# In the attention stage of a two-layer kernel, TensorE makes the next head's pieces before the probability-value products instead of after them

## The chip, the cores and the metric

One core of a Trainium2 chip runs the whole program. The metric is device time in microseconds (us), from launch to finish. TensorE is called PE below, VectorE DVE, ScalarE ACT and GpSimd POOL, as in the profile; SP is SyncE, which issues the transfers here.

## The reference

Two layers work on 1024 tokens of width 256: each adds (mixer output) x silu(mixture output) to x. The change is in the mixer of the first layer, softmax attention with 16 heads of width 128:

```python
q = einsum('bse,ehd->bshd', xn, wq)       # k and v likewise; xn is the layer norm of x
qn = rms_norm(q, q_scale)                 # kn likewise
scores = einsum('bqhd,bkhd->bhqk', qn, kn)
attn = softmax(scores, axis=-1)
out = einsum('bhqk,bkhd->bqhd', attn, v)
s = einsum('bqhd,hde->bqe', out, wo)
```

The other stages (two mixtures of experts, a gated linear attention with its feed-forward part, projections) are as they were.

## The kernel before

Engines are programmed separately, each with its own fixed order of instructions, and they wait for each other by counting semaphores. Every fp32 operand of a large product is split into a high and a low fp16 part, so that a product is three matmuls (high x high, high x low, low x high). ACT writes the high part (an ACTIVATE with Copy), DVE then writes the low part (a SCALAR_TENSOR_TENSOR that subtracts the high part from the PSUM value).

`attention0` goes over the heads t = 0 to 15. A head has eight steps, m = 0 to 7, one for each 128 queries. One step on PE (`head`, L998 to L1010) is:

- `scores` for the tile two ahead, six matmuls of 512 columns (L966 to L970);
- `tile`, twice (called T0 and T1 below): eight transposes of the exponentials of tile m into two PSUM banks (L981). ACT writes their high parts to `a_pT` (L1065), DVE the low parts (L1134);
- `values`: two key blocks of a product of an earlier group of probabilities with V, six matmuls (L992 to L994), which accumulate in bank 6. The fourth piece ends a product: DVE multiplies it (L1150, `finished`), and the next product may start when that is done (`of_ready`);
- `side`: pieces made for a coming head. There are ten of them: four of Q and K (L952 to L954, called qk), two of V (v, same lines), and four that transpose the normalised Q and K (turn, L939). ACT and DVE empty them too (L1034, L1035, L1046, L1041; L1121, L1116).

Which side pieces fall in which step, and which piece of values, is written out in tables. Pieces of T0, T1 and side share a ring of three PSUM banks, taken in the order in which they are made, so a piece needs the bank of the piece three places before it. `wait_bank` waits for the low part of that one by DVE, or, for qk, for its high part by ACT:

```python
SIDE = [("qk", 0), ("qk", 1), ("qk", 2), ("qk", 3), ("v", 0), ("v", 1),
        ("turn", 0, 0), ("turn", 1, 0), ("turn", 0, 1), ("turn", 1, 1)]
MADE = {0: (1, (3,)), 1: (1, (4,)), 2: (1, (5,)), 3: (1, (6, 7)), 4: (1, (8, 9)),
        5: (2, (0,)), 6: (2, (1,)), 7: (2, (2,))}
VALUES = {4: (0, 0, 0), 5: (0, 0, 1), 6: (0, 0, 2), 7: (0, 0, 3), 0: (1, 1, 0), ...}
S_BANK, O_BANK, RING = 0, 6, (4, 5, 7)
```

So in step 3 of a head the ring is used by T0, T1, side 6, side 7, and in step 4 by T0, T1, side 8, side 9. In the other steps it is T0, T1 and one side piece. Head 15 and later parts of head 14 have no side pieces; head 0 has no values in its steps 0 to 3.

ACT's order in step m is: the exponentials of tile m + 1 (L1057), the high parts of T0 and T1, those of the side pieces, and in steps 0 and 4 a copy of a finished output. DVE's order is: `finished` in steps 0 and 4, the maxima of tile m + 2 (L1128), in steps 3 and 7 `inverse` (a TENSOR_SCALAR, L1141, and a RECIPROCAL, L1143), the low parts of T0 and T1, the low parts of the side pieces, and in steps 1 and 7 the sums of squares of a coming head (L1101, L1104).

POOL waits for those sums, computes the normalisation (L890), applies it (L893), and then splits the weights of a head further on with three instructions (L707, L709, L711). It does the splitting in the heads up to 12.

Of the kernel before, what the change touches and what calls it, by code (L numbers as in the profile page):

```python
# [724 lines left out]
def attention0(nc, env, w):  # L725
# [17 lines left out]
    def fixed(t):  # L743
        return isinstance(t, int)

    def coming(t, ahead):

        return not fixed(t) or t + ahead < H
# [37 lines left out]
    def low_count(t, unit):  # L786
        made = units(t)
        return first_low(t) + lows(made[:made.index(unit) + 1])

    def bank_of(r, unit):  # L790
        place = units(r).index(unit) if r < 0 else len(FIRST) + ALL * r + units(r).index(unit)
        return psum[:, RING[place % len(RING)], :]

    with ExitStack() as local:
# [41 lines left out]
        def sides_at(t, m):  # L836
            ahead, sides = MADE[m]
            return [("side", ahead, s) for s in sides] if coming(t, ahead) else []

        with nc.Block() as block:  # L840
# [68 lines left out]
            def _(pe):  # L909
                def wait_bank(t, unit):  # L910

                    mine, place = units(t), units(t).index(unit)
                    if place >= len(RING):
                        user = mine[place - len(RING)]
                        high, low = first_unit(t) + place - len(RING) + 1, first_low(t) + lows(mine[:place - len(RING) + 1])
                    else:
                        if fixed(t) and t < 0:
                            return
                        past = units(t - 1)
                        at = len(past) + place - len(RING)  # L920
                        user, high, low = past[at], first_unit(t) + place - len(RING) + 1, first_low(t) - lows(past[at + 1:])
                    if has_low(user):
                        pe.wait_ge(low_done, low)
                    else:
                        pe.wait_ge(high_done, high)

                def side(t, unit, r):
                    _, ahead, s = unit
                    if r < 0:
                        u, b = ahead, ahead % 2  # L930
                    else:
                        u, b = t + ahead, (r + ahead) % 2
                    kind, out = SIDE[s][0], bank_of(r, unit)
                    wait_bank(t, unit)
                    if kind == "turn":
                        _, j, half = SIDE[s]
                        pe.wait_ge(qkn_ready, 2 * u + half + 1)
                        for k in range(4):
                            last = pe.transpose(out[:, k * P:(k + 1) * P], qk[:, 4 * half + k, j, :], ident[:, :])  # L939
                    else:  # L940
                        if s == 0:
                            pe.wait_ge(w_ready, u + 1)
                        g = SIDE[s][1]
                        tiles, j0, j1 = (2, 0, 2) if kind == "qk" else (4, 2, 3)
                        cols = (j1 - j0) * HD
                        for k in range(tiles):
                            n = g * tiles + k
                            dst = out[:, k * cols:(k + 1) * cols]
                            for c in range(DC):
                                xh, xl = (x[:, c, n * P:(n + 1) * P] for x in (xT_h, xT_l))  # L950
                                wh, wl = (x[b][:, c, j0:j1, :].rearrange("p j d -> p (j d)") for x in (w_h, w_l))
                                pe.matmul(dst, xh, wh, start=(c == 0), stop=False)  # L952
                                pe.matmul(dst, xh, wl, start=False, stop=False)  # L953
                                last = pe.matmul(dst, xl, wh, start=False, stop=(c == DC - 1))  # L954
                    last.then_inc(made, 1)

                def scores(t, m, b, turned):
                    if m == 0:
                        pe.wait_ge(low_done, turned)
                    if not (fixed(t) and t == 0 and m < 2):  # L960
                        pe.wait_ge(exp_ready, QT * t + m - 1)
                    qh, ql = (x[b][:, 0, m * P:(m + 1) * P] for x in (qkT_h, qkT_l))
                    bank = S_BANK + 2 * (m % 2)
                    kh, kl = ([x[b][:, 1, f * HALF:(f + 1) * HALF] for f in range(2)] for x in (qkT_h, qkT_l))
                    for f in range(2):
                        pe.matmul(psum[:, bank + f, :], qh, kh[f], start=True, stop=False)  # L966
                    for f in range(2):
                        pe.matmul(psum[:, bank + f, :], qh, kl[f], start=False, stop=False)  # L968
                    for f in range(2):
                        last = pe.matmul(psum[:, bank + f, :], ql, kh[f], start=False, stop=True)  # L970
                    last.then_inc(s_ready, 1)

                def tile(t, m, h, r):

                    unit = ("tile", m, h)
                    if h == 0:
                        pe.wait_ge(exp_ready, QT * t + m + 1)
                    wait_bank(t, unit)
                    out = bank_of(r, unit)
                    for k in range(4):  # L980
                        last = pe.transpose(out[:, k * P:(k + 1) * P], ex[m % 2][:, (4 * h + k) * P:(4 * h + k + 1) * P], ident[:, :])  # L981
                    last.then_inc(made, 1)

                def values(t, g, piece, r):
                    if piece == 0:
                        pe.wait_ge(low_done, low_count(t, ("tile", 4 * g + 3, 1)))
                        if not (fixed(t) and t == 0 and g == 0):
                            pe.wait_ge(of_ready, 2 * t + g)
                    out, vh, vl = psum[:, O_BANK, :], v_h[r % VB], v_l[r % VB]
                    for k in (2 * piece, 2 * piece + 1):  # L990
                        ph, pl = (pT[g][:, part, k, :] for part in range(2))
                        pe.matmul(out, vh[:, k, :], ph, start=(k == 0), stop=False)  # L992
                        pe.matmul(out, vh[:, k, :], pl, start=False, stop=False)  # L993
                        last = pe.matmul(out, vl[:, k, :], ph, start=False, stop=(k == KT - 1))  # L994
                    if piece == 3:
                        last.then_inc(pv_ready, 1)

                def head(t, r):  # L998
                    for m in range(QT):
                        if m < QT - 2:  # L1000
                            scores(t, m + 2, r % 2, None)
                        elif coming(t, 1):
                            scores(t + 1, m + 2 - QT, (r + 1) % 2, low_count(t, ("side", 1, NS - 1)))
                        for h in range(2):
                            tile(t, m, h, r)
                        ago, g, piece = VALUES[m]
                        if not (fixed(t) and t < ago):
                            values(t - ago, g, piece, r - ago)
                        for unit in sides_at(t, m):
                            side(t, unit, r)  # L1010

                for unit in FIRST:
                    side(-1, unit, -1)
                scores(0, 0, 0, lows(FIRST))
                scores(0, 1, 0, None)
                heads(pe, head)
                for piece in range(4):
                    values(H - 1, 1, piece, H - 1)
# [1264 lines left out]
```

## Time and profile before

| | |
|---|---|
| median of 3 runs | 1379.82 us (1379.44 to 1382.01) |
| profiled execution | 1379.82 us, span of the core's instructions 1377.8 us |
| mean granted TensorE clock | 0.94 of full speed |
| PE matmul busy | 1231.5 us, 89% of the span |
| DVE, ACT, POOL busy | 65%, 50%, 28% |

The attention stage lies between 160 and 800 us of the span. A step there takes PE some 4.8 us and a head 38.4 us. In a timeline row the first number is the start in the span, the second the duration of the row (all of its instructions, if there are several: "x4"), and a bracket at the end gives idle time of the engine before it and what ended it. Durations of matmuls include the draining of the array and overlap, so the distance between two starts tells what a group costs PE.

### The profile page before, as it was taken

The page shows a single profiled execution, that of the slowest core. Times are in us where ns is not written, and L with a number is a line of the kernel's source. Part 1 is how long each engine was busy: PE and PEld are TensorE (multiplying, and loading weights), DVE is VectorE, ACT ScalarE, POOL GpSimd, SP SyncE. Part 2 cuts the span into 40 slices and gives each one's busy share as a digit, 9 for nine tenths or more (in the row PEclk, how much of TensorE's full clock was granted, in tenths as well). Part 3 has the DMA queues.
Part 4 walks back from the last instruction along what each step waited for, and adds up shares of the span by engine and source line. Part 5 has one row for each costly group of instructions (what it writes and reads, how often), then busy time and mean ns, then how long its engine had stood idle before and what let it go on. Part 6 is the DMA issues. An engine that isn't in the chain of part 4 may idle for free. (4 is left out here: it accounts for less than half of the span.)

```text
span 1377.8 us, 23219 instructions
## 1 busy us (share of the span) xinstructions
PE 1231.5 (89%) x7946; PEld 756.1 (55%) x7946; DVE 894.3 (65%) x1468; ACT 688.5 (50%) x1345; POOL 391.9 (28%) x253
## 2 busy tenths in 40 slices
PE   6867889999999989999999967976687999999997
PEld 4455766666666656666666556432234544444443
DVE  4976267777877867778778614479744435555554
ACT  3453366676666656766667512350055324444443
POOL 3712153223323332233222000324341013333332
PEclk9955999999999999999999988789888999999999
DMA  4351001110111111101100021030000043444441
GB/s 146 92 152 57 24 1 28 28 28 9 28 28 28 26 24 28 25 13 28 28 17 17 16 69 31 8 117 0 0 1 0 1 119 114 126 114 122 118 118 53
DMA packets 88096, 68.30 MB, mean 50 GB/s; under 512 B 24464, under 2 KB 79232, under 8 KB 88000
## 3 DMA queue, kind: packets, MB, share of 16 engines
q1 hardware_dynamic: 88000, 67.05, 18.2%
q8 instruction: 57, 0.93, 0.4%
q14 instruction: 39, 0.32, 0.2%
HBM read 65.65 MB, written 1.38 MB: 49 GB/s over the span
## 5 line engine op out<-in xcount | busy, mean ns | idle before, releaser
L1128 DVE TENSOR_REDUCE a_nmax<-psum 128x1 f32<-128x1024 f32 x128 | 156.1, 1219 | 89.3 <-PE psum L970 89.0
L1134 DVE SCALAR_TENSOR_TENSOR a_pT<-psum,a_pT 128x512 f16<-128x512 f32 x256 | 164.3, 683 | 17.4 <-ACT a_pT L1065 15.3
L890 POOL TENSOR_TENSOR a_rnorm<-a_ss,a_power 128x8 f32<-128x8 f32 x32 | 58.4, 1824 | 392.0 <-DVE a_ss L1104 392.0
L2144 POOL TENSOR_TENSOR e_sg<-e_sg,e_cb 128x512 f32<-128x512 f32 x64 | 82.1, 1283 | 242.1 <-ACT e_sg L2092 242.1
L1065 ACT ACTIVATE a_pT<-psum 128x512 f16<-128x512 f32 x256 | 139.6, 604 | 12.6 <-PE psum L981 11.9
L1057 ACT ACTIVATE a_ex<-psum,a_nmax 128x1024 f32<-128x1024 f32 x128 | 142.8, 1116 | 4.7 <-issue 4.5
L981 PEld LDWEIGHTS psum<-ident,a_ex 128*128 128x128 f32 x1024 | 120.4, 141 | 25.1 <-issue 0.7
L981 PE MATMUL psum<-ident,a_ex 128*128 128x128 f32 x1024 | 133.4, 273 | 0.0
L952 PE MATMUL psum<-a_wh,xT_h 128*128 128x128 f16 (+1 forms) x512 | 115.1, 247 | 1.2 <-PEq L578 1.2
L953 PE MATMUL psum<-a_wl,xT_h 128*128 128x128 f16 (+1 forms) x512 | 115.1, 248 | 0.0
L954 PE MATMUL psum<-a_wh,xT_l 128*128 128x128 f16 (+1 forms) x512 | 115.0, 247 | 0.0
L2100 ACT ACTIVATE e_hh<-e_hf 128x512 f16<-128x512 f32 x64 | 40.3, 630 | 143.5 <-DVE e_hf L2169 143.5
L992 PE MATMUL psum<-a_pT,a_vh 128*128 128x512 f16 x256 | 97.0, 379 | 7.0 <-DVE a_of L1150 6.2
L2015 PE MATMUL psum<-xT_h,e_guh 128*128 128x512 f16 x256 | 97.0, 379 | 0.4 <-DVE e_hf L2169 0.4
L994 PE MATMUL psum<-a_pT,a_vl 128*128 128x512 f16 x256 | 97.3, 380 | 0.0
L993 PE MATMUL psum<-a_pT,a_vh 128*128 128x512 f16 x256 | 97.1, 379 | 0.0
L2017 PE MATMUL psum<-xT_h,e_gul 128*128 128x512 f16 x256 | 97.0, 379 | 0.0
L2016 PE MATMUL psum<-xT_l,e_guh 128*128 128x512 f16 x256 | 97.0, 379 | 0.0
L1034 ACT ACTIVATE sq<-psum 128x512 f32<-128x512 f32 x64 | 38.3, 599 | 95.1 <-PE psum L954 95.1
L966 PE MATMUL psum<-a_qkTh 128*128 128x512 f16 x256 | 76.6, 381 | 2.5 <-issue 1.3
L2169 DVE SCALAR_TENSOR_TENSOR e_hf<-psum,e_sg 128x512 f32<-128x512 f32 x64 | 43.8, 685 | 51.5 <-POOL e_sg L2144 51.5
L968 PE MATMUL psum<-a_qkTl,a_qkTh 128*128 128x512 f16 x256 | 76.6, 381 | 0.0
(352 smaller groups left out, 2807.9 us busy)
## 6 DMA issues: line engine op xcount, KB each, us to landing
e_cb<-comb_by_expert SPq DMA_DIRECT2D x64, 256.0 KB, 3.8
a_rb<-row_scales SPq DMA_DIRECT2D x32, 256.0 KB, 4.7
wf<-in_L_ffn_W_gate SPq DMA_DIRECT2D x32, 128.0 KB, 2.3
wf<-in_L_ffn_W_up SPq DMA_DIRECT2D x32, 128.0 KB, 2.4
wf<-in_L_ffn_W_down SPq DMA_DIRECT2D x32, 128.0 KB, 2.9
e_guf<-in_L_ffn_wg SPq DMA_DIRECT2D x32, 128.0 KB, 2.2
e_guf<-in_L_ffn_wu SPq DMA_DIRECT2D x32, 128.0 KB, 2.3
e_dnf<-in_L_ffn_wd SPq DMA_DIRECT2D x32, 128.0 KB, 2.1
```

What stands on the lines that cost most here:

```text
L952: pe.matmul(dst, xh, wh, start=(c == 0), stop=False)
L953: pe.matmul(dst, xh, wl, start=False, stop=False)
L954: last = pe.matmul(dst, xl, wh, start=False, stop=(c == DC - 1))
L981: last = pe.transpose(out[:, k * P:(k + 1) * P], ex[m % 2][:, (4 * h + k) * P:(4 * h + k + 1) * P], ident[:, :])
L992: pe.matmul(out, vh[:, k, :], ph, start=(k == 0), stop=False)
L993: pe.matmul(out, vh[:, k, :], pl, start=False, stop=False)
L994: last = pe.matmul(out, vl[:, k, :], ph, start=False, stop=(k == KT - 1))
L1057: act.activation(ex[m % 2][:, :], score_banks(m), ACT.Exp, bias=nmax[:, m % 2:m % 2 + 1], accum_out=total[g][:, k:k + 1]).then_inc(exp_rea ...
L1065: act.activation(pT[g][:, 0, 4 * h:4 * h + 4, (m % 4) * P:(m % 4 + 1) * P], bank_of(r, unit).rearrange("p (k q) -> p k q", k=4), ACT.Copy, ...
L1128: dve.tensor_reduce(nmax[:, k:k + 1], score_banks(m), AX.X, ALU.max, negate=True).then_inc(max_ready, 1)
L1134: dve.scalar_tensor_tensor(low, bank_of(r, unit).rearrange("p (k q) -> p k q", k=4), PROB, high, ALU.mult, ALU.subtract).then_inc(low_done, 1)
L2015: pe.matmul(out, wh, xT_h[:, c, cols], start=(c == 0), stop=False)
```

## The change

In PE's `head`, the loop over the side pieces of a step stands ahead of the call of `values` instead of behind it. The same instructions are issued, with the same waits; no other engine's order is touched, nor a transfer.

```diff
                         for h in range(2):
                             tile(t, m, h, r)
+                        for unit in sides_at(t, m):
+                            side(t, unit, r)
                         ago, g, piece = VALUES[m]
                         if not (fixed(t) and t < ago):
                             values(t - ago, g, piece, r - ago)
-                        for unit in sides_at(t, m):
-                            side(t, unit, r)
```

## Rows read from the trace of the kernel before

**Rows 1.** Busy time in one stretch of the attention: PE, PEld, DVE, ACT, POOL, clock, DMA.
```profile
320.00:360.00 40.00, 39.39 (x285) 26.98 (x284) 31.56 (x45) 26.33 (x50) 12.04 (x7) 1.00 0.10 24
```

**Rows 2.** Timeline of PE, steps 3 and 4 of head 4.
```profile
350.35 0.59 PE L966 MATMUL psum<-a_qkTh 128*128 128x512 f16 x2
...
351.65 1.04 PE L981 MATMUL psum<-ident,a_ex 128*128 128x128 f32 x8
352.52 0.38 PE L992 MATMUL psum<-a_pT,a_vh 128*128 128x512 f16 x1
...
353.81 0.60 PE L939 MATMUL psum<-ident,qk 128*128 128x128 f32 x4
354.94 0.66 PE L939 MATMUL psum<-ident,qk 128*128 128x128 f32 x4 [0.52 <-DVE a_pT L1134]
355.43 0.59 PE L966 MATMUL psum<-a_qkTh 128*128 128x512 f16 x2
...
359.14 1.04 PE L939 MATMUL psum<-ident,qk 128*128 128x128 f32 x8
360.01 0.59 PE L966 MATMUL psum<-a_qkTh 128*128 128x512 f16 x2
```

**Rows 3.** Waits of PE from 234 to 765 us: total, times, longest.
```profile
PE psum L939 <- DVE a_pT L1134: 6.1, 12, 0.6
```

**Rows 4.** Timeline of DVE in the same head, steps 1 to 4.
```profile
346.46 0.69 DVE L1121 SCALAR_TENSOR_TENSOR a_vl<-psum,a_vh 128x512 f16<-128x512 f32 x1 [1.00 <-ACT a_vh L1046]
...
351.98 1.21 DVE L1128 TENSOR_REDUCE a_nmax<-psum 128x1 f32<-128x1024 f32 x1
353.11 0.95 DVE L1141 TENSOR_SCALAR a_scaled<-a_total 128x4 f32<-128x4 f32 x1
...
354.19 1.29 DVE L1134 SCALAR_TENSOR_TENSOR a_pT<-psum,a_pT 128x512 f16<-128x512 f32 x2
...
358.75 1.28 DVE L1134 SCALAR_TENSOR_TENSOR a_pT<-psum,a_pT 128x512 f16<-128x512 f32 x2
```

**Rows 5.** Timeline of POOL in the same head.
```profile
348.56 2.07 POOL L890 TENSOR_TENSOR a_rnorm<-a_ss,a_power 128x8 f32<-128x8 f32 x1 [8.12 <-DVE a_ss L1104]
...
352.56 1.47 POOL L707 TENSOR_TENSOR a_wh<-a_wf,a_lifts 128x768 f16<-128x768 f32 x1
354.11 1.47 POOL L709 TENSOR_TENSOR a_wf<-a_wf,a_lifts 128x768 f32<-128x768 f32 x1
```

**Rows 6.** Timeline of DVE, step 3 of head 13, where POOL splits no weights.
```profile
705.33 0.16 DVE L1141 TENSOR_SCALAR a_scaled<-a_total 128x4 f32<-128x4 f32 x1
...
705.63 0.69 DVE L1134 SCALAR_TENSOR_TENSOR a_pT<-psum,a_pT 128x512 f16<-128x512 f32 x1
```

**Rows 7.** Timeline of PE: starts of steps 3, 4 and 5 of head 13.
```profile
702.57 0.59 PE L966 MATMUL psum<-a_qkTh 128*128 128x512 f16 x2
...
706.91 0.59 PE L966 MATMUL psum<-a_qkTh 128*128 128x512 f16 x2
...
711.71 0.59 PE L966 MATMUL psum<-a_qkTh 128*128 128x512 f16 x2
```

**Rows 8.** Timeline of PE in head 0, step 3, which has no values.
```profile
200.26 0.66 PE L939 MATMUL psum<-ident,qk 128*128 128x128 f32 x4 [2.35 <-DVE a_pT L1134]
```

**Rows 9.** Stretches with or behind single waits of PE; columns as in rows 1.
```profile
200.00:205.00 5.00, 4.74 (x20) 3.08 (x21) 3.61 (x6) 2.58 (x5) 2.58 (x2) 0.66 0.05 0
...
785.22:790.72 5.50, 3.62 (x17) 1.69 (x18) 1.60 (x3) 0.63 (x1) 0.00 (x0) 1.00 0.11 15
...
950.41:955.34 4.93, 2.85 (x8) 1.07 (x8) 4.89 (x3) 0.20 (x1) 2.03 (x1) 1.00 0.00 0
963.39:968.89 5.50, 3.36 (x4) 1.32 (x5) 5.46 (x3) 0.00 (x0) 2.08 (x1) 0.70 0.00 0
970.06:975.56 5.50, 3.51 (x5) 1.28 (x6) 5.47 (x3) 0.00 (x0) 1.93 (x1) 0.71 0.00 0
1015.28:1020.09 4.81, 2.76 (x12) 1.09 (x12) 4.74 (x3) 4.10 (x7) 2.69 (x2) 1.00 0.00 0
```

## The prediction

> **What bounds the kernel now.** I read the windows view over the attention stage first: in an ordinary 40 us PE is busy 39.39 us at the full clock, while DVE and ACT have 8 and 14 us free [rows 1]. So PE sets the pace, its order is fixed, and whatever makes it wait is paid in full. Then the timeline of PE. The reader is to see there what a step is made of. With step 3 of head 4 starting at 350.35 [rows 2]: scores until 351.65 (1.30 us), T0 and T1 until 352.52 (0.87), values until 353.81 (1.29), side 6 for some 0.44, side 7 from 354.94 to 355.43 (0.49). The step takes 5.08 us, and the next one, until 360.01, 4.58. A step 3 without a wait takes 4.34 us: head 13 shows it, 702.57 to 706.91 [rows 7]. Third, the list of waits: between 234 and 765 us side 7 waits 12 times, once in each of heads 1 to 12, for DVE's low part of T0 (L1134), 6.1 us in all [rows 3]. That is the ring: side 7 takes the bank of T0 of its own step, and side 9 does the same in step 4. All other pieces take a bank that was made a step earlier.
>
> **What the change moves.** No instruction is added or removed. In a step with one side piece, values (1.29 us) moves from ahead of it to behind it. The distance between that piece and the user of its bank in the step before is unchanged, since one call of values lies between them in either order, and the order of T0 and T1 is the same. These steps cost nothing more; the work that covers their bank waits is the rest of the step (3.5 us). What changes there is that ACT and DVE get the side piece 1.29 us earlier.
>
> In steps 3 and 4 it is different. Between T0 and side 7 (or T0 and side 9) values was the cover, and it goes. PE now reaches side 7 at 0.44 + 0.87 + 1.30 = 2.61 us into the step, instead of 3.90.
>
> *Step 4, side 9.* When is T0's low part there? DVE does the maxima first. They can start when the scores end. I have a bound from below, 1.30 us into the step, and one from above, 1.63 (351.98 in step 3, where DVE came late [rows 2, 4]); I take 1.49, midway. From the maxima's start to the next DVE instruction is 1.13 us (351.98 to 353.11), a low part is half of the pair's 1.29, 0.65, and from the low part's end (354.84) to side 7's start (354.94) some 0.09 us [rows 2, 4]. So side 9 starts at 1.49 + 1.13 + 0.65 + 0.09 = 3.36 us, takes 0.49, and values 1.29: the step lasts 5.14 us instead of 4.58, **+0.56**. (The 4.58 hold 0.24 us in which values waited for `finished`; with values last this wait is covered.) The bounds of the maxima's start make it +0.37 to +0.70.
>
> *Step 3, side 7.* Here `inverse` stands between the maxima and the low part, and its cost depends on POOL. In head 13 the TENSOR_SCALAR takes 0.16 us, in head 4 0.95, on four numbers per partition in both [rows 4, 6]. In head 4 it ends at 354.06, when POOL's L707 has ended at 352.56 + 1.47 = 354.03, and slips in before L709 at 354.11 [rows 5]. So a TENSOR_SCALAR that comes while POOL is inside one of these instructions waits until that one ends. The Trainium skill, "SBUF — State Buffer", section "Who interferes with whom", has the rule: DVE and GpSimd share a port pair that one of them holds for its whole instruction; the 0.16 against 0.95 agrees.
>
> Now POOL moves. Its work begins with the sums of squares of step 1, which DVE does behind the low part of side 4 at 346.46; DVE stood idle for 1.00 us before that, until ACT had emptied side 4 [rows 4]. Side 4 is 1.29 us earlier now, so L890 starts at 347.27 instead of 348.56, L707 at 351.27 (until 352.74) and L709 at 352.82 (until 354.29) [rows 5]. The maxima don't move, because the scores of step 3 don't, so the TENSOR_SCALAR comes at 350.35 + 1.49 + 1.13 = 352.97, just inside L709, and waits until 354.29. Before, side 7 started 0.91 us after POOL's instruction ended (354.03 to 354.94); now that gives 355.20. Then 0.49 and values 1.29: step 4 starts at 356.98, against 355.43. **+1.55**. This is what I take. The other bound: if it slips in between L707 and L709, the low part starts 0.30 us after the TENSOR_SCALAR (705.33 to 705.63 [rows 6]), side 7 at 1.49 + 1.13 + 0.30 + 0.65 + 0.09 = 3.66 us, and the step lasts 5.44 us, +0.36. Only 0.15 us divides the two.
>
> *The sum of waits.* Heads 1 to 12: 12 x (1.55 + 0.56) = 25.3 us. Heads 13 and 14 have no splitting: step 3 lasts 5.44 against 4.34, step 4 5.14 against 4.80 [rows 7], 2 x 1.44 = 2.9. Head 0 has no values in step 3; step 4 gives 0.6. Head 15 has no side pieces. Together 28.8 us.
>
> *The clock.* PE now stands idle before side 7 from 353.12 (352.52 + 0.60) to 355.20, 2.08 us. In head 0, where step 3 already runs without values, side 7 waited 2.35 us [rows 8], and the granted clock of the stretch behind it is 0.66: half speed for part of it, 5.00 x 0.34 = 1.7 us lost [rows 9]. Of the waits nearest to 2.08 (stretch less PE busy), those of 2.14 and 1.99 us were followed by a fall to half speed (0.70 and 0.71, 1.6 us lost), those of 2.08 and 2.05 weren't, nor was one of 1.88 [rows 9]. Two of the four nearest fell, so I let the clock fall in 6 of 12 heads, at 1.7 us: 10.2 us. The bounds are none and all twelve (20.4). The shorter waits, 0.6 us before side 9 and 0.9 in heads 13 and 14, leave it up, as the present 0.52 do [rows 1, 2].
>
> *Total.* 28.8 + 10.2 = 39.0 us. The profiled execution took 1379.82 us, which is also the median of the runs (its span is 1377.8; the 2 us around it don't change): 1418.8 us. Where the stall goes: everything behind it on PE is late by as much, up to the end.
>
> **The rivals.**
> - *The TENSOR_SCALAR slips in ahead of L709.* Waits 12 x (0.36 + 0.56) + 2.9 + 0.6 = 14.5 us; side 7 waits only 0.9 us, so the clock stays up. 1394.4 us. For it speaks the margin of 0.15 us, and that it slipped in once [rows 4, 5]; against it, that it needs POOL 0.15 us later than its chain says.
> - *The clock never falls.* 28.8 us, 1408.6. For it: waits of 2.05 and 2.08 that left it up. The Trainium skill, "TensorE: Matmul & The Clock Gate", section "HAM oscillation", describes clocks falling in waits that are longer than these, and by that rule this case would be the likely one; the falls after 1.99 and 2.14 us speak against it.
> - *The clock falls in every head.* 28.8 + 20.4 = 49.2, 1429.0 us. The fall in head 0 speaks for it.
> - *Faster.* One mechanism: ACT gets side pieces 1.29 us earlier, so that the high and low parts of T0 come early enough to end the present waits, 0.74 us in step 3 and 0.24 in step 4, 12 x 0.98 = 11.8 us, 1368.0. It decides if T0's low part is there 2.6 us into the step. But the maxima alone end at 1.49 + 1.21 = 2.70, and they stand ahead of it on DVE; only a DVE that took them later could do it, and its order is fixed.
> - *No change*: the earlier side pieces pay for the stalls elsewhere. Outside steps 3 and 4 PE has nearly no waits to give back [rows 1, 3].
>
> **How the numbers follow.** Forecast with some falls of the clock (its own range 1411 to 1426) 0.55; no fall 0.13; every head 0.07; TENSOR_SCALAR ahead of L709 0.15; no change 0.05; faster 0.04 (rest: 0.01 slower still). The likeliest is 1418.8. The range takes the rivals from 1394 to 1429, with a microsecond for the maxima's start: 1393 to 1431. Within 0.2% (2.8 us) is about what cannot be told from no change: faster 0.04, same 0.05, slower 0.91.
>
> **What would show it.** In the trace after, waits of L939 for L1134 twice in each of heads 1 to 14, near 2.1 us and 0.6 us; steps 3 of 6.6 us and steps 4 of 5.1; L1141 of some 1.3 us ending with L709, and L890 1.29 us earlier in its head; a granted clock below 1.00 behind some of the longer waits; the other steps at some 4.8 us as now; the stages outside the attention as long as before. It is wrong if L1141 takes 0.2 us or less in the heads up to 12, if the waits before side 7 stay under 1 us, or if another instruction of the step starts to wait.

## The result, and the profile after

The changed kernel takes 1415.12 us (median of 4 runs, 1410.79 to 1416.11), against 1379.63 us for the kernel before in the same measurement: ratio 1.025, 95% interval 1.0228 to 1.0273. It is 2.5% or 35.5 us slower. The forecast was 1418.8 us, with 1393 to 1431 as its range. The profiled execution has a span of 1416.2 us (1418.26 us in all), 38.4 us more than before.

The list of PE's waits, from 234 to 790 us (total, times, longest), against [rows 3]:

```profile
PE psum L939 <- DVE a_pT L1134: 34.2, 28, 2.1
```

There are two such waits in each of heads 1 to 14 now, instead of one in each of heads 1 to 12. PE in steps 3 and 4 of head 4, against [rows 2]:

```profile
362.02 0.59 PE L966 MATMUL psum<-a_qkTh 128*128 128x512 f16 x2
...
363.31 1.04 PE L981 MATMUL psum<-ident,a_ex 128*128 128x128 f32 x8
364.19 0.60 PE L939 MATMUL psum<-ident,qk 128*128 128x128 f32 x4
366.85 0.66 PE L939 MATMUL psum<-ident,qk 128*128 128x128 f32 x4 [2.06 <-DVE a_pT L1134]
367.34 0.38 PE L992 MATMUL psum<-a_pT,a_vh 128*128 128x512 f16 x1
...
368.64 0.59 PE L966 MATMUL psum<-a_qkTh 128*128 128x512 f16 x2
...
370.81 0.60 PE L939 MATMUL psum<-ident,qk 128*128 128x128 f32 x4
372.01 0.66 PE L939 MATMUL psum<-ident,qk 128*128 128x128 f32 x4 [0.60 <-DVE a_pT L1134]
```

Side 7 waits 2.06 us and side 9 0.60. Step 3 lasts 6.62 us, from 362.02 to 368.64 (5.08 before), and step 4, which ends at 373.80, behind its values, 5.16 (4.58). What DVE and POOL did meanwhile, against [rows 4, 5], first DVE, then POOL:

```profile
356.83 0.69 DVE L1121 SCALAR_TENSOR_TENSOR a_vl<-psum,a_vh 128x512 f16<-128x512 f32 x1 [0.50 <-ACT a_vh L1046]
...
363.51 1.23 DVE L1128 TENSOR_REDUCE a_nmax<-psum 128x1 f32<-128x1024 f32 x1 [1.09 <-PE psum L970]
364.65 1.31 DVE L1141 TENSOR_SCALAR a_scaled<-a_total 128x4 f32<-128x4 f32 x1
366.00 0.18 DVE L1143 RECIPROCAL a_rtot<-a_scaled 128x4 f32<-128x4 f32 x1
366.10 1.29 DVE L1134 SCALAR_TENSOR_TENSOR a_pT<-psum,a_pT 128x512 f16<-128x512 f32 x2
```
```profile
358.93 2.07 POOL L890 TENSOR_TENSOR a_rnorm<-a_ss,a_power 128x8 f32<-128x8 f32 x1 [6.83 <-DVE a_ss L1104]
...
362.93 1.47 POOL L707 TENSOR_TENSOR a_wh<-a_wf,a_lifts 128x768 f16<-128x768 f32 x1
364.47 1.47 POOL L709 TENSOR_TENSOR a_wf<-a_wf,a_lifts 128x768 f32<-128x768 f32 x1
```

L890 stands 3.09 us ahead of step 3's start; before it stood 1.79 us ahead (348.56 to 350.35), so POOL is 1.30 us earlier. The maxima begin 1.49 us into step 3. The TENSOR_SCALAR comes at 364.65, finds L709 running since 364.47, and ends at 365.96, with it (365.94).

Head 10 shows the other case inside the same execution. There a transfer of weights was late, POOL with it, and the TENSOR_SCALAR came while L707 still ran. POOL, DVE and PE in step 3 of head 10, which starts at 614.18:

```profile
615.91 1.47 POOL L707 TENSOR_TENSOR a_wh<-a_wf,a_lifts 128x768 f16<-128x768 f32 x1 [0.77 <-DMA a_wf<-in_L_attn_wv]
```
```profile
616.82 0.58 DVE L1141 TENSOR_SCALAR a_scaled<-a_total 128x4 f32<-128x4 f32 x1
```
```profile
618.28 0.66 PE L939 MATMUL psum<-ident,qk 128*128 128x128 f32 x4 [1.34 <-DVE a_pT L1134]
```

L707 started 0.82 us later in its step than in head 4 (1.73 us into it instead of 0.91). So the TENSOR_SCALAR waited for the end of L707 instead of that of L709, which is 0.7 us earlier in the step, and side 7's wait is 0.7 us shorter. Last, the clock. Two stretches around such a wait, in heads 3 and 4 (columns: PE, PEld, DVE, ACT, POOL busy, granted clock, DMA):

```profile
324.00:331.00 7.00, 6.23 (x28) 3.62 (x28) 4.68 (x8) 2.70 (x5) 1.51 (x1) 0.76 0.04 0
366.00:372.00 6.00, 4.56 (x28) 2.94 (x28) 5.26 (x9) 3.21 (x6) 1.64 (x1) 1.00 0.04 0
```

Behind one wait of 2.06 us the clock fell to its lower level for a while (7.00 x 0.24 = 1.7 us), behind the next one it did not. In steps 3 and 4 it fell in heads 1, 3, 7, 8 and 11. The two steps together last 13.3 to 13.5 us there, 11.8 in heads 2, 4, 5, 6, 9 and 12.

The account of the 38.4 us, from the starts of the steps in both traces: steps 3 and 4 of heads 1 to 12, 24.8 us in waits and 8.4 in five falls of the clock; heads 13 and 14, 2.9; head 0, -0.8, since the clock had fallen in its step 4 before and did not now; the last step of head 7 and the first of head 8, where one pass of the loop over six heads ends and the next begins, -1.1; ahead of the attention, 2.7, with a mean clock of 0.78 instead of 0.81 in the first 150 us; from head 15 on, 1.5. The last three are not the change's work, as far as the traces show.

### The profile page after: what moved, and what is told of

Read it like the earlier page. It is cut to its first block and busy times, and to the rows that moved or that the text cites. A ratio compares the mean times of both kernels' runs of the same rounds, so it can differ in the third digit from the quotient of the medians.

```text
span 1416.2 us, 23219 instructions
## 1 busy us (share of the span) xinstructions
PE 1243.2 (88%) x7946; PEld 758.6 (54%) x7946; DVE 894.4 (63%) x1468; ACT 695.7 (49%) x1345; POOL 389.3 (27%) x253
## 5 line engine op out<-in xcount | busy, mean ns | idle before, releaser
L890 POOL TENSOR_TENSOR a_rnorm<-a_ss,a_power 128x8 f32<-128x8 f32 x32 | 58.3, 1823 | 424.6 <-DVE a_ss L1104 424.6
L981 PEld LDWEIGHTS psum<-ident,a_ex 128*128 128x128 f32 x1024 | 119.7, 141 | 24.8 <-issue 0.2
L992 PE MATMUL psum<-a_pT,a_vh 128*128 128x512 f16 x256 | 99.7, 389 | 5.7 <-DVE a_of L1150 5.7
L993 PE MATMUL psum<-a_pT,a_vh 128*128 128x512 f16 x256 | 100.0, 391 | 0.0
L939 PE MATMUL psum<-ident,qk 128*128 128x128 f32 x256 | 42.0, 291 | 41.8 <-DVE a_pT L1134 37.2
```

## The experiments

Each was timed beside the kernel before on the same chip. The kernel before took 1383.0 us beside four of them (steps 3 and 4 alone, all the others alone, step 4 alone, step 1 put back), 1386.9 beside four others (step 3 alone and those without the TENSOR_SCALAR, but for the last) and 1386.8 and 1386.9 beside the rest. So ratios and not medians are compared, and a gain or loss "in us" is the ratio times 1379.6, from which the expectations count. In their traces, lines of DVE and ACT in `attention0` stand five lines further down where PE's loop grew (L1139 is the low part, L1146 the TENSOR_SCALAR).

### Steps 3 and 4 alone, and all the others alone

```diff
                         ago, g, piece = VALUES[m]
+                        first = m in (3, 4)
+                        if first:
+                            for unit in sides_at(t, m):
+                                side(t, unit, r)
                         if not (fixed(t) and t < ago):
                             values(t - ago, g, piece, r - ago)
-                        for unit in sides_at(t, m):
-                            side(t, unit, r)
+                        if not first:
+                            for unit in sides_at(t, m):
+                                side(t, unit, r)
```

> Side pieces go ahead of values in steps 3 and 4 only; steps 0, 1, 2, 5, 6, 7 as before. Theory (the cost is the bank waits in steps 3 and 4, and step 1 adds to it by way of POOL): step 1 doesn't move, so POOL isn't 1.29 us earlier, the TENSOR_SCALAR still slips in behind L707, side 7 starts 4.6 us into step 3 after a wait of 1.8 us, step 3 lasts 6.4 us and step 4 5.15. The waits of L939 that end at DVE's low part are 1.8 and 0.6 us, and the granted clock stays at its upper level. 12 x (1.29 + 0.56) + 2.9 + 0.6 = 25.7 us slower than before: 1405. Rival (everything lies in steps 3 and 4 themselves): waits of 2.06 us and falls of the clock as in the changed kernel, 1415.

Measured: ratio 1.0211 (1.0192 to 1.023), +29 us. In the profile (1404.96 us) step 3 lasts 6.37 to 6.40 us and step 4 5.16 in heads 2 to 12, and the clock did not fall in steps 3 and 4 of any head. PE in step 3 of head 4, and two long stretches with the columns of rows 1:

```profile
355.19 0.59 PE L966 MATMUL psum<-a_qkTh 128*128 128x512 f16 x2
...
357.36 0.60 PE L939 MATMUL psum<-ident,qk 128*128 128x128 f32 x4
359.78 0.66 PE L939 MATMUL psum<-ident,qk 128*128 128x128 f32 x4 [1.81 <-DVE a_pT L1139]
...
361.56 0.59 PE L966 MATMUL psum<-a_qkTh 128*128 128x512 f16 x2
```
```profile
234.00:490.00 256.00, 239.22 (x1719) 162.52 (x1717) 192.32 (x270) 166.18 (x306) 79.47 (x47) 1.00 0.10 23
530.00:780.00 250.00, 236.62 (x1692) 160.38 (x1691) 186.25 (x264) 163.25 (x301) 63.62 (x37) 1.00 0.11 21
```

The steps are as expected. The three other runs took 1411 us, 6 more than the profiled execution, at a mean clock of 0.937 instead of 0.942. The kernel before varies in much the same way beside it (1379.3 to 1380.2 us at 0.941 or 0.942, 1380.9 to 1385.4 at 0.936), so this is not of the edit's making; in which stage the clock was lower stays open. In the traces, steps 3 and 4 of heads 1 to 12 together are 22.6 us longer than before here, and 33.2 us longer in the changed kernel: most of the cost comes of the order in these two steps, not all.

The reverse (the same edit with `m not in (3, 4)`):

> The reverse: side pieces go ahead of values in all steps but 3 and 4. Theory: step 1's side piece is 1.29 us earlier, so POOL is, so the TENSOR_SCALAR of step 3 falls inside L709 and side 7 starts 0.26 us later than before: step 3 lasts 5.34 us instead of 5.08, step 4 as before, 12 x 0.26 = 3 us slower, 1382.7. Rival (the other steps' order costs nothing): 1379.7, L141's neighbour L707 still ends the TENSOR_SCALAR. Second rival (earlier side pieces help): under 1379.

Measured: ratio 1.0008 (0.9994 to 1.0021). The timing can't tell it from no change, and the 3 us (1.0022) lie at the upper end of the interval. The trace can. Step 3 is 0.25 us longer in heads 1 to 9, 11 and 12 (5.33 us instead of 5.08 in most), and the other steps are as before, but for head 10, where POOL was late and step 3 took 4.49 us, and for the turn from head 7 to head 8, 1.7 us shorter. DVE in step 3 of head 4, which starts at 351.14:

```profile
353.78 1.31 DVE L1146 TENSOR_SCALAR a_scaled<-a_total 128x4 f32<-128x4 f32 x1
```

It waits for L709 as in the changed kernel. So the order in a step with one side piece costs nothing in that step, but one of these steps costs 0.25 us in step 3, through POOL. That it is step 1, with side 4, the next experiment shows.

### Step 1 put back

```diff
-                        first = m in (3, 4)
+                        first = m != 1
```

(Against the first experiment: side pieces go first in every step but step 1.)

> The changed kernel with step 1 alone put back: values ahead of side 4. Theory: step 1 sets when POOL starts, so this gives the same as steps 3 and 4 alone: wait of 1.8 us before side 7, no fall of the clock, 1405. Rival (step 1 doesn't matter): 1415 with waits of 2.06 us and some falls of the clock.

Measured: ratio 1.0188 (1.0168 to 1.0208), +26 us. Steps 3 of 6.37 us, steps 4 of 5.16, and no fall of the clock in them. As the changed kernel had been timed on another chip, both were run side by side once more:

> The changed kernel again, beside the next one on one chip. Waits of 2.06 us before side 7 and falls of the clock behind some 5 of 12 of them, 0.25 us a head from POOL and 1.6 us from each fall: 8 to 14 us above the changed kernel with step 1 put back.

> The changed kernel with values ahead of side 4 in step 1, timed beside the changed kernel. Theory: 8 to 14 us faster than it, since the TENSOR_SCALAR slips in behind L707 again and the wait of 1.8 us leaves the clock up. Rival (only the 12 x 0.25 us of POOL count, falls of the clock come elsewhere instead): 3 us faster.

Measured: the changed kernel 1417.39 us (ratio 1.0215, 1.0192 to 1.0238), the one with step 1 put back 1409.76 us (1.0171, 1.015 to 1.0192): 7.6 us between them, just under the 8 to 14 expected. The intervals touch, but each of the four executions of the first (from 1413.79 us) is slower than each of the second (up to 1412.75). The traces tell them apart: in the first, step 3 is 6.62 us and in steps 3 and 4 the clock fell in five of the heads 1 to 12 (1, 3, 7, 9 and 11) and in head 0; in the other it is 6.37 us in most heads, and the clock fell in these steps of no head. POOL, DVE and PE around step 3 of head 4, which starts at 359.01, with step 1 put back:

```profile
357.22 2.06 POOL L890 TENSOR_TENSOR a_rnorm<-a_ss,a_power 128x8 f32<-128x8 f32 x1 [8.12 <-DVE a_ss L1109]
```
```profile
361.76 0.95 DVE L1146 TENSOR_SCALAR a_scaled<-a_total 128x4 f32<-128x4 f32 x1
```
```profile
363.59 0.66 PE L939 MATMUL psum<-ident,qk 128*128 128x128 f32 x4 [1.81 <-DVE a_pT L1139]
```

L890 stands 1.79 us ahead of the step again and the TENSOR_SCALAR ends with L707. Heads 0 to 14 together are 11.8 us shorter in this profile than in that of the changed kernel beside it, of which 0.25 us a head make 3 us and the falls of the clock most of the rest; ahead of the attention, where the two kernels are the same, it lost 4.0 us.

The changed kernel itself is 2.5% slower in the first measurement and 2.15% here, on another chip. So the time of steps 3 and 4 alone (1.0211, on a third chip) can't be told from that of the whole change; what separates the two is in their traces.

### Step 3 alone and step 4 alone

The same edit with `m == 3` and with `m == 4`.

> Side pieces go ahead of values in step 3 only. Theory: POOL unmoved, wait of 1.8 us before side 7, step 3 lasts 6.4 us instead of 5.08, heads 13 and 14 5.45 instead of 4.34; step 4 loses the 0.24 us in which values waited for the finished product or keeps it (4.4 to 4.8 us, since the product now ends at the end of step 3): 12 x 1.29 + 2.2 = 17.7 us, 1395 to 1400, no fall of the clock. Rival (the fall of the clock belongs to the order itself): 1405 or more.

Measured: ratio 1.011 (1.0086 to 1.0133), +15 us. Step 3 lasts 6.37 us, step 4 4.34: it lost its whole 0.24 us wait for the finished product. No fall of the clock was expected, and there was one: in head 10 POOL was late, side 7 waited 2.2 us, the clock fell behind it, and steps 3 and 4 took 2.1 us more than in the other heads.

> Side pieces go ahead of values in step 4 only. Theory: side 9 waits 0.6 us, step 4 lasts 5.15 us instead of 4.58 (heads 13 and 14: instead of 4.80), step 3 stays at 5.08: 12 x 0.56 + 2 x 0.35 + 0.6 = 8 us slower, 1387.7; no fall of the clock. Rival (a wait of 0.6 us is taken back by the wait for the finished product that ends): 1379.7 to 1382.

Measured: ratio 1.0137 (1.0116 to 1.0158), +19 us. This is a miss, by more than twofold. Step 4 lasts 5.84 us, not 5.15. DVE and then PE in step 4 of head 4:

```profile
362.11 0.75 DVE L1121 SCALAR_TENSOR_TENSOR a_qkTl<-psum,a_qk_scale,a_qkTh 128x512 f16<-128x512 f32 x1 [0.21 <-ACT a_qkTh L1046]
362.77 0.68 DVE L1155 TENSOR_TENSOR a_of<-psum,a_rb 128x512 f32<-128x512 f32 x1
363.37 1.22 DVE L1133 TENSOR_REDUCE a_nmax<-psum 128x1 f32<-128x1024 f32 x1
364.50 1.28 DVE L1139 SCALAR_TENSOR_TENSOR a_pT<-psum,a_pT 128x512 f16<-128x512 f32 x2
```
```profile
361.18 0.59 PE L966 MATMUL psum<-a_qkTh 128*128 128x512 f16 x2
...
363.35 0.60 PE L939 MATMUL psum<-ident,qk 128*128 128x128 f32 x4
365.24 0.66 PE L939 MATMUL psum<-ident,qk 128*128 128x128 f32 x4 [1.29 <-DVE a_pT L1139]
```

With values ahead of the sides in step 3, side 7 is the last thing of that step, so its low part (362.11) and the multiplication behind it (362.77) reach into step 4, and the maxima begin 2.19 us into it, not 1.49. In the changed kernel side 7 is made 1.30 us before step 3 ends, and DVE is idle for 0.5 us when the scores of step 4, which starts at 368.64, are done:

```profile
370.13 1.22 DVE L1128 TENSOR_REDUCE a_nmax<-psum 128x1 f32<-128x1024 f32 x1 [0.52 <-PE psum L970]
```

So the costs of the two steps don't add. Steps 3 and 4 together take 9.66 us before, 10.71 with step 3 alone moved (+1.05), 10.92 with step 4 alone (+1.26) and 11.53 with both (+1.87), so step 4 costs 0.82 us a head when step 3 is moved already.

I took the multiplication's place for the cause and moved it behind the maxima:

```diff
-                        if m % 4 == 0 and past:
-                            finished(t - 1, m // 4)
+                        if m == 0 and past:
+                            finished(t - 1, 0)
                         if m < QT - 2:
                             maxima(t, m + 2)
                         elif coming(t, 1):
                             maxima(t + 1, m + 2 - QT)
+                        if m == 4 and past:
+                            finished(t - 1, 1)
```

> Side pieces ahead of values in step 4 only, as before, but on DVE the maxima of step 4 now stand ahead of the multiplication of the finished product (L1150). Theory for the miss with step 4 alone (19 us instead of 8): DVE still had side 7's low part and that multiplication to do before the maxima, which so began 0.7 us late; then step 4 now lasts 5.15 us instead of 5.84 and the whole 8 us above the kernel before. Rival (the 5.84 have another cause, PE's values or ACT): step 4 stays at 5.8, 19 us above.

Measured: ratio 1.0124 (1.0107 to 1.0142), step 4 5.84 us as with step 4 alone: the expectation was wrong, and could have been seen to be. DVE in step 4 of head 4, which starts at 358.56:

```profile
360.15 1.22 DVE L1133 TENSOR_REDUCE a_nmax<-psum 128x1 f32<-128x1024 f32 x1
361.28 0.68 DVE L1155 TENSOR_TENSOR a_of<-psum,a_rb 128x512 f32<-128x512 f32 x1
361.88 1.28 DVE L1139 SCALAR_TENSOR_TENSOR a_pT<-psum,a_pT 128x512 f16<-128x512 f32 x2
```

Maxima and multiplication stand ahead of T0's low part in either order, and it begins 3.32 us into the step in both (361.88 less 358.56, and 364.50 less 361.18). That side 7's low part, the maxima and the multiplication add up to this is read from the rows; no run takes one of them out of the kernel with step 4 alone.

### Without the TENSOR_SCALAR

```diff
-                    dve.tensor_scalar(scaled[g][:, :], total[g][:, :], PROB, None, ALU.mult).then_inc(scaled_ready, 1)
-                    dve.wait_ge(scaled_ready, 2 * t + g + 1)
-                    dve.reciprocal(rtot[g][:, :], scaled[g][:, :]).then_inc(rt_ready, 1)
+                    dve.reciprocal(rtot[g][:, :], total[g][:, :]).then_inc(rt_ready, 1)
...
-                    dve.tensor_tensor(of[g][:, :], psum[:, O_BANK, :], rb[g][:, :], ALU.mult).then_inc(of_ready, 1)
+                    dve.scalar_tensor_tensor(of[g][:, :], psum[:, O_BANK, :], 1.0 / PROB, rb[g][:, :],
+                                             ALU.mult, ALU.mult).then_inc(of_ready, 1)
```

ACT's wait for `scaled_ready` becomes the same wait for `rt_ready`. In the changed kernel:

> The changed kernel without the TENSOR_SCALAR L1141: its factor 1/4096 moves into the multiplication by the row scale (L1150, now a SCALAR_TENSOR_TENSOR), and the RECIPROCAL reads the row sums directly. Theory: nothing of DVE waits for POOL in step 3 any more, side 7 starts 3.5 us into the step after a wait of 0.75 us, step 3 lasts 5.3 us in all heads 1 to 14, no fall of the clock: 12 x (0.20 + 0.56) + 2.6 + 0.6 = 12.3 us slower than before, 1392. Rival (the RECIPROCAL or the low part waits for POOL in its place): step 3 stays at 6.6 us, 1415.

Measured: ratio 1.0085 (1.0062 to 1.0108), +12 us. Step 3 lasts 5.22 us in most heads, step 4 5.16, and there is no fall of the clock in them. DVE and then POOL in step 3 of head 4, which starts at 353.07:

```profile
354.57 1.22 DVE L1128 TENSOR_REDUCE a_nmax<-psum 128x1 f32<-128x1024 f32 x1 [1.08 <-PE psum L970]
355.71 0.17 DVE L1141 RECIPROCAL a_rtot<-a_total 128x4 f32<-128x4 f32 x1
355.79 1.25 DVE L1134 SCALAR_TENSOR_TENSOR a_pT<-psum,a_pT 128x512 f16<-128x512 f32 x2
```
```profile
355.53 1.47 POOL L709 TENSOR_TENSOR a_wf<-a_wf,a_lifts 128x768 f32<-128x768 f32 x1
```

The RECIPROCAL does not wait, though L709 is running. In the kernel before:

> The kernel before, with the TENSOR_SCALAR taken out in the same way. Theory: the present wait of 0.52 us before side 7 goes, step 3 lasts 4.34 us; step 4 grows from 4.58 to 4.80, as in heads 13 and 14, because values then waits longer for the finished product. 12 x 0.52 = 6 us faster, 1373.4. Rival (the wait comes from the maxima, not from POOL): no change, 1379.6.

Measured: ratio 0.9939 (0.9922 to 0.9956), 8 us faster; steps 3 of 4.34 us and 4 of 4.80, as forecast. It is 2 us more than the 6 expected, which had left out head 0: there the trace shows 2.9 us less.

These two kernels belong side by side, as the change and nothing else divides them: 1397.30 against 1378.11 us on one chip. Without the TENSOR_SCALAR the change costs 19 us, with it 35.5 and 30.6 in its two measurements. In the profiles, it adds 15.6 us to steps 3 and 4 of heads 1 to 12 without the instruction and 33.2 us with it, 8.4 of them in falls of the clock. So about half of what the change costs there hangs on one instruction that takes 0.16 us when it is alone; the other half is DVE's own chain.

Last, the second product's multiplication is moved on DVE as well, from step 4 to step 3:

```diff
-                        if m % 4 == 0 and past:
-                            finished(t - 1, m // 4)
+                        if m == 0 and past:
+                            finished(t - 1, 0)
...
                         for h in range(2):
                             tile(t, m, h, r)
+                        if m == 3 and past:
+                            finished(t - 1, 1)
                         for unit in sides_at(t, m):
```

> The same without TENSOR_SCALAR, and DVE does the multiplication of the second product (L1150, step 4) already in step 3, behind the low parts of T0 and T1 and ahead of those of the side pieces. Theory: values of step 4 no longer waits, steps 3 and 4 last 4.34 us each: 12 x 0.98 + 2 x 0.46 = 12.7 us faster than before, 1367. Rival (the low parts of the side pieces, 0.7 us later, make a transpose of step 4 wait): 1370 to 1374.

Measured: ratio 0.9886 (0.9864 to 0.9907), 1.1% faster than the kernel before, 1369.96 us against 1386.86. Steps 3 and 4 last 4.34 us each, a head 37.37 instead of 38.36. Here too head 0 gives 2.9 us that were not expected. PE's waits from 234 to 760 us:

```profile
PE psum L992 <- DVE a_of L1148: 4.8, 1, 4.8
PE psum L966 <- issue: 0.9, 1, 0.9
PE psum L968 <- issue: 0.5, 1, 0.5
```

The bank waits of heads 1 to 14 are gone; what is left lies in head 8. At last, on top of it, the change's order in all steps but 3 and 4:

> The fastest version so far (no TENSOR_SCALAR, the second product's multiplication in step 3) with side pieces ahead of values in all steps but 3 and 4. Theory (in these steps the order costs nothing, and the 0.25 us a head that it cost in the kernel before came by way of POOL and the TENSOR_SCALAR alone): heads of 37.4 us as without it, 1.1 to 1.2% faster than the kernel before. Rival (earlier side pieces cost or give something of their own): heads longer or shorter than 37.37 us, in steps other than 3 and 4.

Measured: ratio 0.9879 (0.9858 to 0.99), with heads of 37.37 us as without it. Heads 6, 11 and 13 are 0.4 to 1.0 us longer, by stops in steps 2, 3 and 6 (in head 6 ACT stood idle for 3.1 us ahead of one side piece, for a reason that the profile does not give); head 10 has such a stop without this order. Heads 0 to 14 together differ by 0.9 us. In a kernel in which POOL can't reach side 7, neither trace nor time shows that the order in steps 0, 1, 2, 5, 6 and 7 is worth anything, in either direction.

## Why the prediction was right, and where it was not exact

**PE sets the pace, and waits are paid in full**: right. What steps 3 and 4 gained or lost in waits came back in the length of the head.

**Side 7 and side 9 lose their cover**: right, for both. Steps 3 and 4 alone carry most of the cost.

**Step 4, +0.56**: 0.58 in the changed kernel (5.16 less 4.58). The maxima began 1.49 us into the step, as taken. The middle of the prediction's bounds, 1.30 and 1.63, is 1.47, so that the number hit to the hundredth is luck, if a small one. What the prediction did not say is that this term holds only because step 3 is changed too. Alone it is 1.26, as the run with step 4 alone showed: the prediction lets the maxima start by the end of the scores, and in that run side 7's low part and the multiplication keep DVE from them.

**Step 3, +1.55**: 1.54. The chain over POOL (side 4, sums of squares, L890, L707, L709) shifted by 1.30 us, and the TENSOR_SCALAR fell into L709 with 0.18 us to spare. Putting step 1 back took 0.25 us a head away, and taking the instruction out took 1.40.

**Heads 13, 14 and 0**: the first two gave the 2.9 us. Head 0 became 0.8 us shorter, not 0.6 longer: the waits in its step 4 came, but the fall of the clock that it had before did not. In the second profile of the changed kernel it did (step 4 of 6.68 us).

**The clock, 6 falls at 1.7 us**: 5 falls in heads 1 to 12 in both profiles, some 1.7 us each, 8.4 us for the 10.2 forecast. The 6 were a count drawn from four waits of other stages and not worked out, so their being near is luck in part. The falls came behind waits of 1.89, 2.06 (three times, within 0.01 us) and 2.09 us in the first profile, and waits of 2.06 and 2.09 us brought none in other heads, nor did one of 2.34 us in head 0, behind which it fell in the second profile. So the length alone does not decide. What else does stays open. Waits of 1.6 to 1.85 us, where POOL was not moved, brought no fall in any of three profiles (35 waits).

**The rivals.** The TENSOR_SCALAR came ahead of L709 in head 10 of the first profile and in heads 10 and 12 of the second, each time with POOL made late by a transfer of weights, and not by the 0.15 us of the prediction's margin. No fall of the clock, a fall in every head, no change and faster did not happen. By the rule of the Trainium skill, "TensorE: Matmul & The Clock Gate", section "HAM oscillation", which has the clock fall behind longer waits than these, it should have stayed up. Here it fell behind five of eleven waits of 1.9 to 2.1 us, so the measurement decides against that rule in this kernel.

**The size**: 38.4 us in the profiled execution against 39.0 forecast, 35.5 in the medians, and 30.6 in the medians of the second measurement. Part of the agreement of the profile is luck: 2.7 us lie ahead of the attention and 1.5 from head 15 on, where the change moves nothing, and they stand in for the 1.8 us that the clock took less than forecast and the 1.4 that head 0 did. The range gave the start of the maxima one microsecond; by the prediction's own bounds, +0.37 to +0.70 a head, it is some 2.

## What to carry to other kernels

Where an engine is saturated and takes its buffers from a short ring, what stands between a buffer's filling and its next use is the cover of the emptying engine's whole queue, not only of the emptying; add up what stands ahead of it there. That includes what was left over from the step before, as the run with step 4 alone showed. Then follow each piece that moves to the engines that start on it, here PE, ACT, DVE, POOL and back to DVE: a small instruction that waits for POOL's running one can turn a head start of 1.3 us into a loss of 0.25 us a head, and that came with falls of the clock. The sum of two moves is not the move of both, so undo each alone before crediting it.

## What the runs showed of the hardware

- A DVE TENSOR_SCALAR on 128x4 fp32 elements in SBUF took 0.16 us alone and 0.58, 0.95 or 1.31 us when a POOL TENSOR_TENSOR was running, each time until that one's end. A gap of 0.08 us between two POOL instructions was enough for it to get in ahead of the second (354.03 to 354.11 in [rows 4, 5]). A RECIPROCAL of the same size took 0.17 us beside the same POOL work, and the low part's SCALAR_TENSOR_TENSOR, which reads fp32 from PSUM, 0.66 to 0.69 us in all cases. The Trainium skill, "SBUF — State Buffer", section "Who interferes with whom", names `tensor_scalar` among the operations that can take the shared ports, and the 1.31 us against 0.16 agree.
- The granted clock fell to its lower level behind 5 of 11 waits of 1.9 to 2.1 us with PE busy before and after them (and behind 5 of 10 of 2.0 to 2.2 us in the second profile), and behind none of 35 waits of 1.6 to 1.85 us. A fall cost some 1.7 us.
